# A Runge-Kutta chain beside a mixture of experts: the known terms of a stage move into the product's PSUM bank

## The chip, the cores and the metric

The kernel runs on one core of a Trainium2 chip. The metric is the device time of one execution in microseconds (us). The engines are named as in the profile: PE is the matrix engine, DVE the vector engine, ACT the scalar engine, POOL GpSimd, SP the engine that issues most transfers.

## What is computed

A state (q, p) of 64 batch rows by 512 numbers is carried through 64 steps of a fourth-order Runge-Kutta rule. The 64 x 64 states q that come out are tokens; each goes through a shared feed-forward part and through two of eight experts, and is added to x. The part that the change touches is the derivative, evaluated four times in a step:

```python
def _derivative(q, p, drive, coupling, bias):
    i_couple = jnp.tanh(q) @ coupling.T
    dq = q - q ** 3 / 3.0 - p + drive + i_couple + bias
    dp = EPSILON * (q + ALPHA - BETA * p)
    return (dq, dp)
...
dq1, dp1 = _derivative(q, p, drive, coupling, bias)
dq2, dp2 = _derivative(q + 0.5 * DT * dq1, p + 0.5 * DT * dp1, drive, coupling, bias)
dq3, dp3 = _derivative(q + 0.5 * DT * dq2, p + 0.5 * DT * dp2, drive, coupling, bias)
dq4, dp4 = _derivative(q + DT * dq3, p + DT * dp3, drive, coupling, bias)
q_next = q + DT / 6.0 * (dq1 + 2 * dq2 + 2 * dq3 + dq4)
p_next = p + DT / 6.0 * (dp1 + 2 * dp2 + 2 * dp3 + dp4)
```

Each next stage needs the one before it, so the 256 evaluations form one chain. The feed-forward work hangs on finished tokens and fills the engines beside it.

## The kernel before

The chain runs in 32 tiles of two steps, so a tile has eight stages, i = 0 to 7; k = i mod 4 is the stage within its step. The state lies transposed, 128 partitions by 4 x 64 numbers in f32. The engines are programmed apart, each with its own order written out by hand in `tile_part`, and wait for one another by semaphores. An engine takes its instructions strictly in that order.

**A stage of the chain** goes like this. ACT takes the tanh of the new state and copies it to f16, scaled (`tanh_of`); PE multiplies it with the two halves of the coupling matrix, 32 matmuls (L1047, L1048), and after DVE has written the low half of the tanh (`tanh_rest`, L810) another 16 (L1052). All 48 write one PSUM bank, `ps_rk`; the first has `start=True`. DVE has meanwhile built in `base` everything else that the next state needs, with three operations (`base_of`: L747, L760, L766). One more (`next_state`: L785, or L781 and the clamp L783 where k = 3) adds `ps_rk` times a factor to `base`: that is the next q. POOL computes q - p into `vel` (L512), ACT scales it (L618), POOL adds it to p (L523). Sums for the last stage of a step are gathered on DVE (L744, L769, L794, L798, L802, L804) and POOL (L518, L520).

**Beside the chain**, PE fills each stage with one part of the feed-forward work of the tile before, in program order behind the 48 matmuls: in an even stage an up product (`up_of`, 24 matmuls L1071), in an odd stage a down product (`down_of`, nine matmuls L1085) and three transposes (`turn_of`, L1078, which wait for DVE's `hidden`, L949, which waits for ACT's `gate_of`, L633). In tiles 1 to 7 only the shared part runs (up in stages 0 and 2, down in 3 and 5) and the weights are still being split into halves on ACT, DVE and POOL; from tile 8 two expert jobs fill the other stages. On ACT the scaling of `vel` stands ahead of `gate_of` in stages 1, 3, 5 and 7. On POOL `add_result` (L557) stands behind stages 0 and 2, and `send_rows` (L539, two transfers each) behind stages 2 and 4 in every second (the odd) tile. The list of tokens of the experts (`routing`) is made by small DVE operations spread over the tiles. After the chain, experts alone run for the last 187 us.

## Time and profile before

| | us |
|---|---|
| median of 3 runs | 1388.11 (1387.26 to 1389.01) |
| the profiled execution, its own time | 1387.69 |
| its span in the profile | 1386.0 |
| PE / DVE / ACT / POOL busy | 1230.2 / 1068.4 / 641.0 / 838.6 |

One execution of the core was profiled. The span is from its first to its last instruction. A busy time is what the engine spent in instructions; PE's overlap each other, so that a busy PE isn't one at its peak. Numbers behind an L are lines of the kernel.

### The profile page before, as it was taken

To read this page: it belongs to the slowest core of one execution; us is meant where nothing else is said; L and a number is where in the kernel's file an instruction comes from. 1 tells how busy PE (TensorE), PEld (TensorE's weight loads), DVE (VectorE), ACT (ScalarE), POOL (GpSimd) and SP (SyncE) were. 2 spreads that over 40 slices of the span, in tenths; PEclk is the share of its full clock that TensorE was granted. 3 is DMA by queue.
4 is the path that set the end of the run, shared out by engine and by line. 5 is a ranking of instruction groups with operands and counts; after the bars stand their busy time and mean duration, and the time that the engine had idled before them with its cause. 6 is when DMAs were issued, how large, how long until landed. Compare 5 with 4: busy or idle time off the path is not lost.

```text
span 1386.0 us, 45976 instructions
## 1 busy us (share of the span) xinstructions
PE 1230.2 (89%) x17700; PEld 879.6 (63%) x17700; DVE 1068.4 (77%) x3018; ACT 641.0 (46%) x1662; POOL 838.6 (61%) x1004
## 2 busy tenths in 40 slices
PE   3676667768999999999999999999999999989996
PEld 3555555555677676767676767677777777645553
DVE  7898898898888897889787888888888888631111
ACT  4655555554444544444444544444544454312221
POOL 5666767676666656665666675766666665542222
PEclk9898888899999999999999999999999999999999
DMA  7332324122433334343434343434344334355554
GB/s 250 128 93 93 116 88 131 36 55 55 79 79 63 79 58 94 52 90 58 86 61 94 63 92 54 94 63 89 68 78 78 72 75 64 85 154 83 86 83 62
DMA packets 172357, 117.19 MB, mean 85 GB/s; under 512 B 136112, under 2 KB 144432, under 8 KB 170864
## 3 DMA queue, kind: packets, MB, share of 16 engines
q1 hardware_dynamic: 156016, 76.16, 24.7%
q0 software_dynamic: 16128, 38.09, 13.7%
q8 instruction: 146, 2.39, 0.7%
q14 instruction: 67, 0.55, 0.1%
HBM read 39.95 MB, written 47.00 MB: 63 GB/s over the span
## 4 chain that ended last, share of the span: by engine, by line
PE 58%; DVE 22%; issue 6%; POOL 6%; ACT 6%; DMA 1%; SPq 0%; POOLq 0%; DVEq 0%
PE ps_g L1071 14%; PE ps_u L1071 14%; PE ps_y L1085 10%; PE ps_rk L1047 6%; PE ps_rk L1052 6%; PE ps_rk L1048 6%; POOL expert_rows L539 2%; DVE tanh L760 2%; DVE th L810 2%; DVE arena L319 2%; PE ps_t L1078 2%; DVE q L785 2%; DVE tanh L747 2%; DVE base L766 2%; ACT th L610 1%
## 5 line engine op out<-in xcount | busy, mean ns | idle before, releaser
L1047 PE MATMUL ps_rk<-th,cw 128*128 128x64 f16 x4096 | 282.3, 195 | 99.2 <-ACT th L610 87.8
L1047 PEld LDWEIGHTS ps_rk<-th,cw 128*128 128x128 f16 x4096 | 262.6, 99 | 118.3 <-ACT th L610 96.2
L1085 PE MATMUL ps_y<-arena,ht 128*128 (+3 forms) x1224 | 293.3, 385 | 1.8 <-DVE ht L953 1.6
L1048 PE MATMUL ps_rk<-th,cw 128*128 128x64 f16 x4096 | 282.0, 195 | 0.0
L1071 PE MATMUL ps_g<-arena 128*128 x864 | 261.2, 315 | 12.5 <-issue 6.3
L512 POOL TENSOR_TENSOR vel<-q,p 128x256 f32<-128x256 f32 x256 | 229.2, 895 | 60.5 <-DVE q L785 44.6
L523 POOL TENSOR_TENSOR p<-p,vel 128x256 f32<-128x256 f32 x192 | 143.7, 748 | 196.3 <-DVE base L766 119.0
L1048 PEld LDWEIGHTS ps_rk<-th,cw 128*128 128x128 f16 x4096 | 257.2, 99 | 6.4
L1071 PE MATMUL ps_u<-arena 128*128 x864 | 261.0, 315 | 0.0
L1071 PE MATMUL ps_g<-arena,qp 128*128 128x352 f16 x768 | 233.8, 317 | 0.0
L1071 PE MATMUL ps_u<-arena,qp 128*128 128x352 f16 x768 | 233.4, 317 | 0.0
L608 ACT ACTIVATE tanh<-q 128x256 f32<-128x256 f32 x193 | 74.8, 387 | 269.5 <-DVE q L785 266.7
L1085 PEld LDWEIGHTS ps_y<-arena,ht 128*128 128x128 f16 (+1 forms) x1224 | 114.0, 99 | 122.4 <-issue 11.0
L1052 PE MATMUL ps_rk<-th,cw 128*128 128x64 f16 x4096 | 168.9, 196 | 9.9 <-DVE th L810 9.7
L618 ACT ACTIVATE vel<-vel 128x256 f32<-128x256 f32 x256 | 106.0, 414 | 153.3 <-POOL vel L512 153.2
L949 DVE SCALAR_TENSOR_TENSOR hid<-ps_u,hid 128x352 f32<-128x352 f32 x136 | 70.4, 518 | 112.6 <-ACT hid L633 112.6
L1052 PEld LDWEIGHTS ps_rk<-th,cw 128*128 128x128 f16 x4096 | 143.0, 100 | 12.6 <-DVE th L810 11.8
L810 DVE SCALAR_TENSOR_TENSOR th<-tanh,th 128x256 f16<-128x256 f32 x256 | 107.1, 418 | 46.3 <-ACT tanh L613 45.1
L633 ACT ACTIVATE hid<-ps_g 128x352 f32<-128x352 f32 x136 | 62.4, 459 | 139.5 <-PE ps_u L1071 139.4
L510 POOL TENSOR_TENSOR ref<-q,drv 128x256 f32<-128x256 f32 x64 | 57.2, 894 | 112.9 <-DVE q L783 106.4
L1071 PEld LDWEIGHTS ps_g<-arena 128*128 128x128 f16 x864 | 85.1, 98 | 56.3 <-issue 15.2
L766 DVE SCALAR_TENSOR_TENSOR base<-p,tanh 128x256 f32<-128x256 f32 x256 | 107.9, 421 | 15.8 <-DVE tanh L760 0.9
(138 smaller groups left out, 2281.0 us busy)
## 6 DMA issues: line engine op xcount, KB each, us to landing
arena<-in_up SPq DMA_DIRECT2D x10, 1408.0 KB, 7.5
result<-res SPq DMA_DIRECT2D x33, 256.0 KB, 2.0
drv<-in_drive SPq DMA_DIRECT2D x64, 128.0 KB, 2.2
res<-in_rows SPq DMA_DIRECT2D x32, 256.0 KB, 3.7
arena<-in_down SPq DMA_DIRECT2D x20, 256.0 KB, 5.1
arena<-in_down SPq DMA_DIRECT2D x10, 192.0 KB, 6.1
arena<-expert_rows SPq DMA_TRANSPOSE x72, 4.1
tok<-expert_rows SPq DMA_DIRECT2D x72, 0.5 KB, 1.8
```

The source lines that it names most:

```text
L512: tt(vel[:], q[k][:], p[k][:], ALU.subtract).then_inc(s["v_rdy"], 1)
L523: tt(p[k + 1][:], p[0][:], vel[:], ALU.add).then_inc(s["p_rdy"], 1)
L608: act.activation(tanh, src[:], ACT.Tanh).then_inc(s["tanh_rdy"], 1)
L618: act.activation(vel[:], vel[:], ACT.Copy, scale=STEP[k] * EPS * BETA).then_inc(s["w_rdy"], 1)
L766: stt(base[:], p[k][:], -STEP[k] / BETA, cube, ALU.mult, ALU.add).then_inc(s["base_rdy"], 1)
L810: stt(th[:, 1], tanh, ST, th[:, 0], ALU.mult, ALU.subtract).then_inc(s["tl_rdy"], 1)
L949: stt(hid[:], ps_u[:, 0:H], SH / (SW * SX), hid[:], ALU.mult, ALU.mult).then_inc(s["h_rdy"], 1)
L1047: mm(ps_rk[:, o], lo, th[:, 0, k], start=o == k == 0, stop=False)
L1048: mm(ps_rk[:, o], hi, th[:, 0, k], start=False, stop=False)
L1052: last = mm(ps_rk[:, o], cw[:, 0, k, o * P:(o + 1) * P], th[:, 1, k], start=False, stop=o == k == NC - 1)
L1071: last = mm(ps[:, 0:H], x[:, a, k], weights(P, b, (2 * k + half) * H, H), start=k == 0 and a == b, stop=k == NC - 1 and a == 1)
L1085: last = mm(ps_y[:], ht[0:hn, a, k], weights(hn, b, UP + k * N, N), start=first and k == 0 and a == b, stop=final and k == len(HK) - 1 and ...
```

## The change

- Before the 48 products of a stage, PE now runs one small matmul with `start=True` into the whole bank (`open_bank`: one row by 256 columns). Its values don't matter: DVE overwrites them with the terms of the stage that don't hang on q's cube (`seed`), and the 48 products, all with `start=False` now, add to that. For k = 0 and 3 the terms other than q are gathered ahead in a new tile `given`.
- `base` holds only the cubic term (one operation in place of three), and `next_state` is `ps_rk` minus `base`.
- So that no factor is needed on the bank, the state is kept in units of 2 to the 30th, and the tanh is scaled by the stage's step length.
- `open_bank` waits for the new state (where k = 3 for the value before the clamp) and stands inside the feed-forward work on PE: behind half of an up product, behind the first three of nine matmuls of a down product, or right behind the 48 where there is no such work. `seed` stands on DVE right behind `next_state`.
- The sums of the second-last and the last stage of a step (k = 2 and 3), with the new `given` and the clamp of p, move ahead of `next_state` on DVE. The two sums on POOL move from stage k = 3, behind its `vel`, to stage k = 2, behind its p.

```diff
+                if k < 3:
+                    pool.wait_ge(s["w_rdy"], g + 1)
+                    tt(p[k + 1][:], p[0][:], vel[:], ALU.add).then_inc(s["p_rdy"], 1)
...
+                if k == 2:
+                    pool.wait_ge(s["p_rdy"], pos.tiles(3 * STEPS, 0, 3 * st + 3))
                     tt(p[1][:], p[1][:], p[3][:], ALU.add).then_inc(s["psum3a"], 1)
                     pool.wait_ge(s["psum3a"], t + 1)
                     tt(p[1][:], p[1][:], p[0][:], ALU.subtract).then_inc(s["psum3"], 1)
...
-                stt(cube, cube, 1.0, q[k][:], ALU.subtract, ALU.mult).then_inc(s["cubic_rdy"], 1)
+                stt(base[:], cube, STEP[k], q[k][:], ALU.subtract, ALU.mult).then_inc(s["cubic_rdy"], 1)
...
-                    stt(q[k + 1][:], ps_rk[:], STEP[k] / (SW * ST), base[:], ALU.mult, ALU.add).then_inc(s["q_rdy"], 1)
+                    tt(q[k + 1][:], ps_rk[:], base[:], ALU.subtract).then_inc(s["q_rdy"], 1)
...
+            def seed(pos, i):
...
+                dve.wait_ge(s["swept"], g + 1)
+                if k == 0:
+                    dve.wait_ge(s["q_rdy"], g + 1)
+                    dve.wait_ge(s["given0"], t + 1)
+                    tt(ps_rk[:], q[0][:], given[:], ALU.add).then_inc(s["seed_rdy"], 1)
...
+                else:
+                    dve.wait_ge(s["ref_rdy" if k == 1 else "ref2_rdy"], t + 1)
+                    p_ready(dve, pos, i)
+                    stt(ps_rk[:], p[k][:], -STEP[k] / BETA, ref[:], ALU.mult, ALU.add).then_inc(s["seed_rdy"], 1)
...
+                        sums(pos, i)
+                        if i == STAGES - 1:
+                            given_to_first(pos, 1)
+                        if i == GS - 1 and more:
+                            given_to_first(next_tile(pos), 0)
                         next_state(pos, i)
+                        if i < GS - 1:
+                            seed(pos, i + 1)
...
+                pe.wait_ge(s["seed_rdy"], pos.tiles(GS, 0, i + 1))
                 pe.wait_ge(s["th_rdy"], pos.tiles(GS, 0, i + 1))
...
+            def open_bank(pos, i):
+
+
+                k = i % STAGES
+                if k == 3:
+                    pe.wait_ge(s["next_raw"], pos.tiles(STEPS, 0, i // STAGES + 1))
+                else:
+                    pe.wait_ge(s["q_rdy"], pos.tiles(GS, 0, i + 2))
+                mm(ps_rk[:].rearrange("p k b -> p (k b)"), ones[0:1, :], upper_row, start=True,
+                   stop=False).then_inc(s["swept"], 1)
...
                 for k, (_, hn) in enumerate(HK):
+                    if k == 1 and stage is not None:
+                        open_bank(pos, stage)
```

The order on DVE in stage 3 of an odd tile, before (L760 and L766 build `base`, `hid` is the feed-forward's `hidden`, L781 and L783 are `next_state`, lines on `away` and `cols` belong to the routing):

```order
L760 SCALAR_TENSOR_TENSOR tanh<-tanh,q 128x256 [waits cubic_rdy,qsum]
L926 SCALAR_TENSOR_TENSOR away<-away,code 128x8 [waits route]
L766 SCALAR_TENSOR_TENSOR base<-p,tanh 128x256 [waits half_base,p_rdy]
L949 SCALAR_TENSOR_TENSOR hid<-ps_u,hid 128x352 [waits sg_rdy]
L928 TENSOR_TENSOR away<-away,here 128x8 [waits route]
L781 SCALAR_TENSOR_TENSOR base<-ps_rk,base 128x256 [waits rk_mm,base_rdy]
L783 TENSOR_SCALAR q<-base 128x256 [waits next_raw]
```

and with the change (L811 and L813 finish the step's p, L794 is the new `given`, L765 and L767 are `next_state`, L779 is `seed`):

```order
L747 SCALAR_TENSOR_TENSOR base<-tanh,q 128x256 [waits sq_rdy]
L940 SCALAR_TENSOR_TENSOR here<-away,here 128x8 [waits route]
L942 SCALAR_TENSOR_TENSOR away<-away,code 128x8 [waits route]
L965 SCALAR_TENSOR_TENSOR hid<-ps_u,hid 128x352 [waits sg_rdy]
L944 TENSOR_TENSOR away<-away,here 128x8 [waits route]
L811 SCALAR_TENSOR_TENSOR p<-p,vel 128x256 [waits w_rdy,psum3]
L813 TENSOR_SCALAR p<-p 128x256 [waits psum4]
L794 SCALAR_TENSOR_TENSOR given<-p,drv 128x256 [waits d_rdy,p0_rdy]
L765 TENSOR_TENSOR base<-ps_rk,base 128x256 [waits rk_mm,cubic_rdy]
L767 TENSOR_SCALAR q<-base 128x256 [waits next_raw]
L779 TENSOR_TENSOR ps_rk<-q,given 128x256 [waits given0,q_rdy,swept]
```

Three operations that stood behind `next_state` or weren't there now stand between `hid` and it.

The order on POOL from stage 2 to stage 3 of an odd tile, before (L523 is the p of stage 3, L557 `add_result`, L539 `send_rows`, L512 the `vel` of stage 3, L518 and L520 the two sums):

```order
L523 TENSOR_TENSOR p<-p,vel 128x256 [waits w_rdy,base_rdy,psum1]
L557 DMA result<-y,tok 4224x512 [waits y_free,y_rdy]
L539 DMA expert_rows<-io,idx 33920x521 [waits idx_rdy,rows_rdy,tags_rdy]
L539 DMA expert_rows<-io,idx 33920x521
L512 TENSOR_TENSOR vel<-q,p 128x256 [waits p_rdy,q_rdy]
L518 TENSOR_TENSOR p<-p 128x256
L520 TENSOR_TENSOR p<-p 128x256 [waits psum3a]
```

and with the change:

```order
L526 TENSOR_TENSOR p<-p,vel 128x256 [waits w_rdy,seed_rdy,psum1]
L531 TENSOR_TENSOR p<-p 128x256 [waits p_rdy]
L533 TENSOR_TENSOR p<-p 128x256 [waits psum3a]
L561 DMA result<-y,tok 4224x512 [waits y_free,y_rdy]
L543 DMA expert_rows<-io,idx 33920x521 [waits idx_rdy,rows_rdy,tags_rdy]
L543 DMA expert_rows<-io,idx 33920x521
L511 TENSOR_TENSOR vel<-q,p 128x256 [waits p_rdy,q_rdy]
```

The two sums now stand ahead of the transfers and of the `vel` of stage 3, and the p ahead of them no longer waits for `base`.

The order on PE in stage 3, with the change (before, the nine L1085 stood together):

```order
L1081 MATMUL ps_rk<-th,cw 128x64 x16
L1129 MATMUL ps_y<-arena,ht 128x512 x3
L1093 MATMUL ps_rk<-cw,ones 128x256 [waits next_raw]
L1129 MATMUL ps_y<-arena,ht 128x512 x6
L1120 MATMUL ps_t<-ident,hid 128x128 x2 [waits h_rdy]
L1120 MATMUL ps_t<-ident,hid 96x128
```

Six of nine down matmuls and the transposes now stand behind a wait for the stage's new state.

## Rows read from the trace of the kernel before

**Rows 1.** The page, busy tenths of each engine in 40 slices

```profile
PE   3676667768999999999999999999999999989996
PEclk9898888899999999999999999999999999999999
```

**Rows 2.** Windows: engines' busy us in each stretch (instructions), clock, DMA

```profile
core 0: us, PE busy (x) PEld busy (x) DVE busy (x) ACT busy (x) POOL busy (x), PEclk, DMA share, GB/s
122.00:163.00 41.00, 28.64 (x472) 21.77 (x472) 34.79 (x90) 22.82 (x54) 29.41 (x33) 0.83 0.34 106
...
834.90:870.80 35.90, 35.59 (x544) 26.02 (x543) 32.35 (x96) 17.65 (x50) 21.82 (x26) 1.00 0.36 61
870.90:908.00 37.10, 35.76 (x548) 25.71 (x546) 29.86 (x91) 17.20 (x47) 25.59 (x30) 1.00 0.38 88
```

**Rows 3.** Chain of waits, 700 to 745 us, PE: start, us, pieces

```profile
715.17 1.94 PE ps_y L1085 x9
717.12 0.39 PE ps_t L1078 x3
...
718.91 0.15 PE ps_g L1071
```

**Rows 4.** Groups by line, 359 to 1199 us: busy us, mean ns | idle before

```profile
L518 POOL TENSOR_TENSOR p<-p 128x256 f32<-128x256 f32 x46 | 40.3, 875 | 0.0
...
L520 POOL TENSOR_TENSOR p<-p 128x256 f32<-128x256 f32 x46 | 36.2, 787 | 3.6
...
L794 DVE SCALAR_TENSOR_TENSOR p<-p 128x256 f32<-128x256 f32 x46 | 27.8, 604 | 0.0
```

**Rows 5.** Timeline of DVE, odd tile 23, stage 3: start us, us

```profile
889.29 0.53 DVE L949 SCALAR_TENSOR_TENSOR hid<-ps_u,hid 128x352 f32<-128x352 f32 x1 [2.34 <-ACT hid L633]
...
889.89 0.41 DVE L781 SCALAR_TENSOR_TENSOR base<-ps_rk,base 128x256 f32<-128x256 f32 x1
890.34 0.29 DVE L783 TENSOR_SCALAR q<-base 128x256 f32<-128x256 f32 x1
```

**Rows 6.** Timeline of ACT, the same tile, stages 2 and 3

```profile
881.27 0.41 ACT L618 ACTIVATE vel<-vel 128x256 f32<-128x256 f32 x1
...
888.49 0.42 ACT L618 ACTIVATE vel<-vel 128x256 f32<-128x256 f32 x1 [3.81 <-POOL vel L512]
888.82 0.45 ACT L633 ACTIVATE hid<-ps_g 128x352 f32<-128x352 f32 x1
```

**Rows 7.** Timeline of POOL, the same tile, stages 2 and 3

```profile
882.42 0.79 POOL L523 TENSOR_TENSOR p<-p,vel 128x256 f32<-128x256 f32 x1 [2.18 <-DVE base L766]
...
887.72 0.74 POOL L512 TENSOR_TENSOR vel<-q,p 128x256 f32<-128x256 f32 x1
```

**Rows 8.** Timeline of PE, the same tile, stage 3

```profile
887.19 2.11 PE L1085 MATMUL ps_y<-arena,ht 128*128 128x512 f16 x9
889.87 0.55 PE L1078 MATMUL ps_t<-ident,hid 128*128 128x128 f32 x3 [0.57 <-DVE hid L949]
891.19 0.20 PE L1047 MATMUL ps_rk<-th,cw 128*128 128x64 f16 x1 [0.77 <-ACT th L610]
```

**Rows 9.** Timeline of POOL, even tile 22, stages 2 and 3

```profile
846.87 0.79 POOL L523 TENSOR_TENSOR p<-p,vel 128x256 f32<-128x256 f32 x1 [2.18 <-DVE base L766]
...
848.86 1.29 POOL L512 TENSOR_TENSOR vel<-q,p 128x256 f32<-128x256 f32 x1
```

**Rows 10.** Timeline of ACT, even tile 22, stage 2

```profile
845.72 0.41 ACT L618 ACTIVATE vel<-vel 128x256 f32<-128x256 f32 x1
```

**Rows 11.** Timeline of PE, even tile 22, stage 3 and start of 4

```profile
851.64 2.11 PE L1085 MATMUL ps_y<-arena,ht 128*128 128x512 f16 x9
...
854.39 0.20 PE L1047 MATMUL ps_rk<-th,cw 128*128 128x64 f16 x1 [0.31 <-ACT th L610]
```

**Rows 12.** Windows: one long idle stretch of PE, and the one behind it

```profile
307.10:310.60 3.50, 0.00 (x0) 0.00 (x0) 3.46 (x10) 1.51 (x5) 3.01 (x3) 1.00 0.00 0
311.40:314.80 3.40, 3.40 (x33) 2.01 (x30) 2.48 (x6) 2.19 (x6) 2.85 (x5) 0.51 0.33 124
```

More of the change, by code:

```diff
@@ L34 @@
 SX = 2.0 ** 11
-ST = 2.0 ** 15
+ST = [h * 2.0 ** 22 for h in STEP]
+UNIT = SW * 2.0 ** 22
 SH = 2.0 ** 4
@@ L192, in build @@
         base = sb("base", [P, NC, B])
+        given = sb("given", [P, NC, B])
         vel = sb("vel", [P, NC, B])
@@ L507, in stage @@
                 pool.wait_ge(s["q_rdy"], g + 1)
+                p_ready(pool, pos, i)
+                tt(vel[:], q[k][:], p[k][:], ALU.subtract).then_inc(s["v_rdy"], 1)
                 if k == 0:
@@ L964, in tile_part @@
                     if chain:
[L965 removed]
+                        cubic_of(pos, i, ffn)
                     else:
@@ L980, in tile_part @@
                     if chain:
+                        sums(pos, i)
[3 more added lines that the diff above has]
+                            given_to_first(next_tile(pos), 0)
                         next_state(pos, i)
+                        if i < GS - 1:
+                            seed(pos, i + 1)
+                        elif more:
+                            seed(next_tile(pos), 0)
                     if routed:
@@ L984, in tile_part @@
                     if chain:
-                        sums(pos, i)
+                        late_sum(pos, i)
                         if i == 0:
@@ L1018, in _ @@
             drive_of(Pos(0), 0)
+            given_to_first(Pos(0), 0)
+            seed(Pos(0), 0)
             for n in range(TILES + 1):
@@ L1065, in router, with up_of @@
                 last.then_inc(s["lg_mm"], 1)
-            def up_of(pos, j, x, weights):
+            def up_of(pos, j, x, weights, stage=None):
                 for k in range(NC):
+                    if k == 2 and stage is not None:
+                        open_bank(pos, stage)
                     for a, b in PAIRS:
@@ L1079, in turn_of, with down_of @@
                 last.then_inc(s["ht_mm"], 1)
-            def down_of(pos, j, weights, first=True, final=True):
+            def down_of(pos, j, weights, first=True, final=True, stage=None):
                 pe.wait_ge(s["hts_rdy"], pos.jobs(j) + 1)
                 for k, (_, hn) in enumerate(HK):
+                    if k == 1 and stage is not None:
+                        open_bank(pos, stage)
                     for a, b in PAIRS:
@@ L1136, in tile_part @@
                         chain_of(pos, i)
+                    stage = i if chain and (pos.tile < TILES - 1 or i < GS - 1) else None
+                    busy = ffn and i in (0, 2, 3, 5) or before and i == 1 or experts and i in (4, 6, 7)
+                    if stage is not None and not busy:
+                        open_bank(pos, stage)
                     if ffn and i == 0:
@@ L1143, in tile_part @@
                         router(pos)
-                        up_of(pos, 0, qp, shared(0))
+                        up_of(pos, 0, qp, shared(0), stage)
                         if experts:
@@ L1165, in tile_part @@
                     if experts and i == 4:
-                        expert_up(pos, 0, 2, e[0])
+                        expert_up(pos, 0, 2, e[0], stage)
                     if ffn and i == 5:
@@ L1169, in tile_part @@
                             split_until(pe, 2 * PER)
-                        down_of(pos, 1, shared(1), first=False)
+                        down_of(pos, 1, shared(1), first=False, stage=stage)
                     if experts and i == 5:
@@ L1195, in _ @@
             pe.wait_ge(s["set_up"], 1)
+            for o in range(NC):
+                last = mm(ps_rk[:, o], ones[:], ones[:, 0:B], start=o == 0, stop=False)
+            last.then_inc(s["swept"], 1)
             for n in range(TILES):
```

125 lines of the change are left out of this document (60 added, 65 removed).

## The prediction

> **What bounds the kernel now.** I read the slices of the page first. PE is full in every slice from the ninth to the 34th, and there the clock is granted in full; before that it is busy six or seven tenths [rows 1]. So there are two regimes, and the windows tell them apart [rows 2]. In the early stretch 122 to 163 (tile 3) PE is busy 28.64 of 41 us and DVE 34.79: DVE, with the splitting of the weights on top, sets the pace of tiles 0 to 7. In the late ones PE is busy 35.59 of 35.90 us in the even tile 22 and 35.76 of 37.10 in the odd tile 23. The reader is to see that 24 of the 32 tiles have no PE time to give away, and that DVE, the engine the change relieves, isn't what they wait for. Then I read a late tile on each engine. In the odd one PE's missing 1.3 us lie in stage 3: a wait for `hid` of 0.57 and for the tanh of 0.77 [rows 8]. DVE had stood still for 2.34 us ahead of `hid` [rows 5]; that waited for ACT, which had waited 3.81 us for `vel` from POOL [rows 6]; and POOL was late since its transfers stand ahead of that `vel` [rows 7]. That string, POOL, ACT, DVE, PE, is the tightest place of a tile, and the change touches each link of it.
>
> **What DVE saves.** Three operations go in each step of four stages (`base` took three a stage, cubic term and seed take two, so four fewer; the sum L744 goes into the last seed, one fewer; two on `given` are new), six in a tile. One takes 0.41 us [rows 5]. Six are at most 2.5 us in a tile. In the late tiles this is worth nothing by itself. In tiles 0 to 7 it is worth 8 x 2.5 = 20 us at the most, less whatever the change makes them wait for.
>
> **What the opening matmul costs by its length.** The trace has none with 256 columns. The nearest rows are 0.15 us for 352 columns and 1.94 / 9 = 0.216 for 512 [rows 3]; by columns 256 take 0.11, and between nothing (hidden in a wait) and 0.15 are the bounds. Eight in a tile are 0.87 us. In the 24 late tiles that lies on the path: 21 us.
>
> **What its place costs.** PE can't go past it before the new state is there. In an up stage it has 12 matmuls x 0.15 = 1.8 us of other work first, in a down stage only 3 x 0.216 = 0.65. When DVE is free, the state is there about 0.7 us behind the last of the 48 (`next_state` takes 0.41 [rows 5], and it has to be let go and to report), so stages 1 and 5 lose about nothing. Stages 3 and 7 are another matter, since DVE isn't free.
>
> *Stage 3, odd tile.* The `vel` of stage 2 is scaled at 881.27 + 0.41 = 881.68 [rows 6], but POOL took up the p of stage 3 only at 882.42, held by `base` [rows 7]. With the change it may start when the scaling is done. The earlier openings shift that by some 0.3, so 882.05. Behind it now stand the two sums, 0.88 and 0.79 [rows 4], then the transfers as before, and the `vel` that started 882.42 to 887.72 = 5.30 behind the p [rows 7]. It starts at 882.05 + 5.30 + 1.6 = 888.95 and ends at 889.7. ACT: 0.42 and 0.45 [rows 6], overlapping a little, to 890.5. DVE: `hid` 0.53 to 891.05; then the three that moved in, 0.41, 0.29 and 0.41, to 892.15; then the value before the clamp, 0.41, to 892.6 [rows 5]. Before, that one ended at 890.3. PE opens at 892.65, and still has six down matmuls (1.3) and the transposes (0.39) [rows 3] to do ahead of the next 48: 894.4 where it was 891.19 [rows 8]. **+3.2 us**. Before, those six were done while PE would wait anyway; now they stand behind the wait.
>
> *Stage 3, even tile.* No transfer of rows stands in the way, but the same string: scaling done at 846.13 [rows 10], with the shift p at 846.5 in place of 846.87 [rows 9]. Its `vel` ended 848.86 + 1.29 = 850.15, 3.28 behind the p; now 846.5 + 3.28 + 1.6 = 851.4. ACT to 852.3, `hid` 852.8, the three to 853.85, the next value 854.3, PE again 0.05 + 0.11 + 1.3 + 0.39 later: 856.1 where it was 854.39 [rows 11]. **+1.7 us**.
>
> *Stage 7.* POOL has no transfer here. ACT's gate runs behind the start of the 48 (0.2 + 0.45), `hid` (0.53) ends 1.2 us in, the three end at 2.3, the state is there at 2.7. PE has the 48 (1.4) and three matmuls (0.65) done at 2.05. It stalls 0.65 and opens, **+0.75 us**, in both kinds of tile.
>
> *Stage 6* has four sums and the output add (L958) ahead of `next_state`, in even tiles routing too. I take +0.4 in even, +0.1 in odd tiles (0 to 0.6). The openings of stages 4 to 6 are 0.33; those of 0 to 2 are in the stage 3 terms.
>
> Sum: an even tile +1.7 + 0.33 + 0.4 + 0.75 = 3.2, an odd one +3.2 + 0.33 + 0.1 + 0.75 = 4.4.
>
> **The clock.** The odd stage 3 would leave PE idle from the third down matmul to the opening, some 4.1 us. The trace shows what such a stretch does: PE stood idle from 307.1 to 310.6 at a clock of 1.00, and from 311.4 to 314.8 it was busy all through at 0.51, the lower of the two levels, 1.2 GHz instead of 2.4 [rows 12]. 3.4 us of work at half speed cost 1.7 us. I take that once in each odd tile, 12 x 1.7 = 20 us; the bounds are nothing and twice as much.
>
> **The early tiles.** The gain is at most 20 us. Against it, stage 3 loses up to 2.7 in each of tiles 1 to 7 (the same string stands there), 19 us, and stages without other PE work wait for the seed, which ends later than the tanh. I take +5, between -20 and +19.
>
> A row bears on that last point. The DVE sum L794, both inputs in SBUF, takes 0.60 us in the mean where POOL may be running [rows 4], 0.2 more than one with an input in PSUM [rows 5]. The Trainium skill, SBUF — State Buffer, "Who interferes with whom", says why: such an instruction and a GpSimd one that reads SBUF exclude each other for their whole length. The seeds of k = 1 and 2 have two SBUF inputs and start just when POOL takes up `vel`. By that rule, with half of L512's 0.74 us [rows 7] as the wait, the 29 early stages without other PE work would cost 11 us more.
>
> **The sum** against the profiled execution (1387.69; its span 1386.0; the median is 0.4 higher, so I use them as one): 11 even late tiles x 3.2 = 35, 12 odd ones x 4.4 = 53, tile 8 (no job before it) 2.5, clock 20, early tiles 5. 1387.7 + 115.5 = 1503 us. The 187 us of the tail aren't touched.
>
> **Rivals.**
> - *The clock doesn't fall.* All terms stand but the 20 us: 1483. For it: the 4.1 us stand in dense work, while the early idle stretches stand among others. Against it: none of the stretches over 3.4 us that I looked at in the early part was without a slower one behind.
> - *The string isn't lengthened*, as POOL's sums fit in the time it idled (2.18 us ahead of its p [rows 7, 9]) and DVE, relieved, makes up for the three. Then only the openings stay, 21 us, against up to 20 in the early tiles: 1389, and up to 1409 if those give nothing. Against it: the idle time lies ahead of the p, which ACT holds, and the sums stand behind it.
> - *Faster.* `base` no longer holds the p of stage 3, which starts 0.7 us earlier. If the two sums on POOL were hidden (point of decision: they take less than that 0.7 on the string, not 1.6) and the three DVE operations too, the 1.3 us that odd tiles wait would go (12 x 1.3 = 16) along with 20 in the early tiles, against 21 for openings: 1373. Rows 7 speak against it: nothing stands still between that p and `vel`.
> - *It doesn't do what it says:* `seed` on DVE stands in line for the opening, which in an up stage comes 1.8 us behind the 48, so DVE idles 1.1 us there and is late with the low half of the tanh. That would make every up stage longer by up to 0.5: 24 x 4 x 0.5 = 48 us more, 1551. Against it: the low half is wanted only 3.6 - 1.8 + 0.9 = 2.7 us behind the opening, and DVE has about 1.4 us of work till then.
>
> **How the numbers follow.** 0.58 for the forecast, 0.20 for the clock that stays up, 0.10 for openings alone, 0.06 for faster, 0.06 for the late seeds. The range holds the first two whole, with their bounds: from below no clock term (-20), two thirds of the stage terms (-30) and the early gain (-25), about 1430; from above a second stretch at half clock (+20) and the early loss (+14), about 1540. What a measurement of this kernel can tell from no change is 0.2%, 2.8 us. Faster by more than that 0.06, within it 0.02, slower 0.92.
>
> **What would show it.** In the profile after: DVE about 80 us less busy, PE's group of one-row matmuls 255 with idle time ahead of them that a next-state operation ends, most of it in stage 3; odd tiles of some 43 us where they were 37.1, even ones of 39; `vel` of stage 3 about 1.2 us later behind the stage's start than before; the clock at its lower level once in each odd tile. I'm wrong if the idle time ahead of the opening is short in stages 3 and 7, if the p of stage 3 starts more than 1 us earlier, or if the early tiles shrink by more than 2 us each.

## The result, and the profile after

The changed kernel takes **1591.22 us** (1589.71 to 1594.22), the one before 1388.4: ratio 1.1465 [1.1445, 1.1484], 203 us slower. 1503 was forecast, in a range to 1540. The direction was right, the size was not: 115 us were seen coming, 88 were not. The profiled execution took 1589.71, with a span of 1588.0.

The page of the changed kernel, busy engines and slices:

```profile
PE 1352.1 (85%) x17959; PEld 913.5 (58%) x17959; DVE 1102.4 (69%) x2826; ACT 641.1 (40%) x1662; POOL 828.6 (52%) x1004
...
PE   3777667777899998989898989999898989898997
...
PEclk8787988898999999999999999999999999999999
```

DVE has 192 instructions fewer and yet is busy for 34 us more (1068.4 before). PE has holes in the middle of the run where [rows 1] showed none, and the clock is below full for longer at the start: the trace's clock records hold 75 us at the lower of its two levels in tiles 0 to 7 before, 126 now.

The windows of tile 3, of the even tile 22, of the odd tile 23, and of 3.4 us in tile 23:

```profile
core 0: us, PE busy (x) PEld busy (x) DVE busy (x) ACT busy (x) POOL busy (x), PEclk, DMA share, GB/s
141.30:187.90 46.60, 30.58 (x485) 22.20 (x484) 36.70 (x84) 22.62 (x55) 29.09 (x33) 0.91 0.28 94
972.10:1012.90 40.80, 38.16 (x549) 25.73 (x549) 33.09 (x88) 17.54 (x50) 21.63 (x26) 1.00 0.31 54
1012.90:1057.50 44.60, 40.28 (x557) 27.04 (x558) 30.93 (x84) 17.34 (x47) 25.40 (x30) 0.96 0.33 73
1036.90:1040.30 3.40, 3.40 (x34) 2.55 (x33) 2.26 (x8) 1.35 (x4) 1.44 (x3) 0.50 0.00 0
```

Against [rows 2]: tile 3 grew by 5.6 us, the even tile by 4.9 with 2.6 us of idle PE, the odd one by 7.5 with 4.3. Over all tiles (I take a tile from one clamped state to the next): tiles 0 to 7 end at 369.0, where it was 323.1, **+46**; tiles 8 to 31 take 1032.8 for 876.9, **+156**; the tail is as it was.

Tiles 0 to 7 whole, before, with the change, and in the last run below (columns as above):

```profile
0.00:323.10 323.10, 213.19 (x3684) 163.35 (x3684) 281.54 (x688) 183.05 (x440) 220.31 (x296) 0.88 0.34 108
0.00:369.00 369.00, 248.51 (x3752) 180.94 (x3752) 288.18 (x642) 181.80 (x440) 216.18 (x296) 0.83 0.29 95
0.00:363.00 363.00, 246.07 (x3752) 181.48 (x3752) 271.62 (x642) 185.07 (x440) 214.60 (x296) 0.83 0.29 96
```

DVE was the busiest engine there before, idle for 42 us in all. With the change it is busy for 7 us more and idle for 81: its work hardly grew, it waits.

The odd stage 3, timeline of POOL, ACT, DVE and PE, put together from the four engines' answers (start us, us):

```profile
1025.49 0.73 POOL L526 TENSOR_TENSOR p<-p,vel 128x256 f32<-128x256 f32 x1 [2.13 <-ACT vel L623]
1026.30 0.87 POOL L531 TENSOR_TENSOR p<-p 128x256 f32<-128x256 f32 x1
1027.24 0.79 POOL L533 TENSOR_TENSOR p<-p 128x256 f32<-128x256 f32 x1
1028.19 1.59 POOL L561 DMA_INDIRECT result<-y,tok  x1 [0.16 <-issue]
...
1032.39 0.73 POOL L511 TENSOR_TENSOR vel<-q,p 128x256 f32<-128x256 f32 x1
```

```profile
1033.15 0.42 ACT L623 ACTIVATE vel<-vel 128x256 f32<-128x256 f32 x1 [3.36 <-POOL vel L511]
```

```profile
1033.96 0.53 DVE L965 SCALAR_TENSOR_TENSOR hid<-ps_u,hid 128x352 f32<-128x352 f32 x1 [2.86 <-ACT hid L638]
...
1035.25 0.43 DVE L794 SCALAR_TENSOR_TENSOR given<-p,drv 128x256 f32<-128x256 f32 x1
1035.59 0.42 DVE L765 TENSOR_TENSOR base<-ps_rk,base 128x256 f32<-128x256 f32 x1
```

```profile
1036.07 0.28 PE L1093 MATMUL ps_rk<-cw,ones 1*128 1x256 f16 x1 [3.11 <-DVE base L765]
1036.28 2.14 PE L1129 MATMUL ps_y<-arena,ht 128*128 128x512 f16 x6
...
1038.85 0.26 PE L1076 MATMUL ps_rk<-th,cw 128*128 128x64 f16 x1
```

This is the string of [rows 5 to 8], lengthened link by link as forecast: the two sums stand ahead of the transfers, `vel` comes 19.5 us into the tile for 16.8, three DVE operations stand between `hid` and the state, and the six down matmuls wait behind the opening. Then most of those six run at half clock (the last line of the windows above: 0.50), as [rows 12] suggested. That happened in 11 of the 12 odd tiles.

What the forecast did not have is in the groups by line (mean ns | idle time before, with what ended it):

```profile
L787 DVE SCALAR_TENSOR_TENSOR ps_rk<-p,ref 128x256 f32<-128x256 f32 x128 | 93.8, 733 | 127.5 <-PE ps_rk L1093 124.9 <-POOL p L526 2.6
L779 DVE TENSOR_TENSOR ps_rk<-q,given 128x256 f32<-128x256 f32 x64 | 63.6, 994 | 6.2 <-PE ps_rk L1093 0.8
L783 DVE SCALAR_TENSOR_TENSOR ps_rk<-q,given 128x256 f32<-128x256 f32 x64 | 47.3, 740 | 27.0 <-PE ps_rk L1093 27.0
```

```profile
L1093 PE MATMUL ps_rk<-cw,ones 1*128 1x256 f16 x255 | 72.5, 284 | 127.7 <-DVE base L765 72.7 <-DVE q L769 54.0
```

A seed takes 0.73 to 0.99 us where [rows 5] have 0.41 for such an operation, and DVE stands still 153 us ahead of seeds until PE has opened, while PE stands still 128 us ahead of openings until DVE has the state: each waits for the other, in turn.

The worst one is in tile 3, stage 6 (DVE, POOL and PE of the changed kernel, timeline):

```profile
174.71 3.73 DVE L787 SCALAR_TENSOR_TENSOR ps_rk<-p,ref 128x256 f32<-128x256 f32 x1 [1.06 <-POOL p L526]
```

```profile
174.53 0.72 POOL L528 TENSOR_TENSOR drv<-drv,q 128x256 f32<-128x256 f32 x1
175.22 2.25 POOL L318 TENSOR_TENSOR arena<-arena 128x512 f16<-128x512 f32 x2
177.44 0.71 POOL L511 TENSOR_TENSOR vel<-q,p 128x256 f32<-128x256 f32 x1
```

```profile
178.50 0.20 PE L1076 MATMUL ps_rk<-th,cw 128*128 128x64 f16 x1 [3.11 <-DVE ps_rk L787]
```

The seed lasts 3.73 us, until POOL's four operations in a row are done, and PE waits for it.

### The profile page after: what moved, and what is told of

The parts are those of the page before. It is cut to its first block, busy times and chain, and to the rows that moved or that the text cites. A ratio compares the mean times of both kernels' runs of the same rounds, so it can differ in the third digit from the quotient of the medians.

```text
span 1588.0 us, 46493 instructions
## 1 busy us (share of the span) xinstructions
PE 1352.1 (85%) x17959; PEld 913.5 (58%) x17959; DVE 1102.4 (69%) x2826; ACT 641.1 (40%) x1662; POOL 828.6 (52%) x1004
## 4 chain that ended last, share of the span: by engine, by line
PE 50%; DVE 29%; issue 10%; POOL 7%; ACT 3%; DMA 1%; DVEq 0%; SPq 0%; POOLq 0%
PE ps_g L1113 11%; PE ps_u L1113 10%; PE ps_y L1129 10%; PE ps_rk L1081 4%; PE ps_rk L1076 4%; PE ps_rk L1077 4%; PE ps_rk L1093 4%; DVE ps_rk L787 3%; PE ps_t L1120 2%; POOL expert_rows L543 2%; DVE q L769 2%; DVE base L765 2%; DVE th L826 2%; DVE p L811 2%; DVE base L747 2%
## 5 line engine op out<-in xcount | busy, mean ns | idle before, releaser
L511 POOL TENSOR_TENSOR vel<-q,p 128x256 f32<-128x256 f32 x256 | 210.2, 821 | 360.1 <-DVE q L767 233.8
L1076 PE MATMUL ps_rk<-th,cw 128*128 128x64 f16 x4096 | 299.5, 199 | 38.8 <-DVE ps_rk L779 17.1
L1129 PE MATMUL ps_y<-arena,ht 128*128 (+3 forms) x1224 | 319.0, 393 | 1.8 <-DVE ht L969 1.6
L1076 PEld LDWEIGHTS ps_rk<-th,cw 128*128 128x128 f16 x4096 | 281.2, 102 | 54.1 <-DVE ps_rk L787 16.9
L1077 PE MATMUL ps_rk<-th,cw 128*128 128x64 f16 x4096 | 299.1, 199 | 0.0
L1077 PEld LDWEIGHTS ps_rk<-th,cw 128*128 128x128 f16 x4096 | 274.3, 102 | 8.2 <-issue 1.1
L526 POOL TENSOR_TENSOR p<-p,vel 128x256 f32<-128x256 f32 x192 | 147.1, 766 | 172.2 <-ACT vel L623 169.4
L1081 PE MATMUL ps_rk<-th,cw 128*128 128x64 f16 x4096 | 175.4, 199 | 14.9 <-DVE th L826 14.7
L787 DVE SCALAR_TENSOR_TENSOR ps_rk<-p,ref 128x256 f32<-128x256 f32 x128 | 93.8, 733 | 127.5 <-PE ps_rk L1093 124.9
L1093 PE MATMUL ps_rk<-cw,ones 1*128 1x256 f16 x255 | 72.5, 284 | 127.7 <-DVE base L765 72.7
L1129 PEld LDWEIGHTS ps_y<-arena,ht 128*128 128x128 f16 (+1 forms) x1224 | 105.2, 99 | 110.1 <-issue 11.4
L1081 PEld LDWEIGHTS ps_rk<-th,cw 128*128 128x128 f16 x4096 | 150.1, 102 | 17.2 <-DVE th L826 17.1
L1093 PEld LDWEIGHTS ps_rk<-cw,ones 1*128 1x128 f16 x255 | 23.2, 91 | 219.7 <-DVE q L769 101.4
L769 DVE TENSOR_TENSOR q<-ps_rk,base 128x256 f32<-128x256 f32 x192 | 80.6, 420 | 88.6 <-PE ps_rk L1081 87.7
```

The lines of the kernel that those rows point to most:

```text
L511: tt(vel[:], q[k][:], p[k][:], ALU.subtract).then_inc(s["v_rdy"], 1)
L526: tt(p[k + 1][:], p[0][:], vel[:], ALU.add).then_inc(s["p_rdy"], 1)
L769: tt(q[k + 1][:], ps_rk[:], base[:], ALU.subtract).then_inc(s["q_rdy"], 1)
L787: stt(ps_rk[:], p[k][:], -STEP[k] / BETA, ref[:], ALU.mult, ALU.add).then_inc(s["seed_rdy"], 1)
L1076: mm(ps_rk[:, o], lo, th[:, 0, k], start=False, stop=False)
L1077: mm(ps_rk[:, o], hi, th[:, 0, k], start=False, stop=False)
```

## The experiments

Each run was timed beside the kernel before (1385.6 to 1388.5 in the five groups of runs), and ratios, as well as differences to the kernel before, go by the one beside it; differences to the changed kernel go by its 1591.2. "Late tiles" are 8 to 31; the means of even tiles leave out tile 8, which has no job before it.

| run | us | ratio to before, interval | end of tile 7 | late even / odd tile, us |
|---|---|---|---|---|
| before | 1388.4 | 1 | 323.1 | 35.8 / 37.2 |
| changed | 1591.2 | 1.147 [1.145, 1.148] | 369.0 | 40.8 / 45.1 |
| waits alone, on before | 1415.6 | 1.022 [1.016, 1.027] | 326.1 | 36.8 / 38.7 |
| openings alone, on before | 1453.6 | 1.049 [1.046, 1.052] | 324.0 | 38.0 / 40.5 |
| and a seed, POOL kept off it | 1537.9 | 1.109 [1.104, 1.115] | 365.4 | 39.7 / 42.3 |
| and a seed, POOL beside it | 1624.3 | 1.172 [1.163, 1.180] | 385.0 | 43.8 / 43.7 |
| changed, `vel` behind the seed | 1570.2 | 1.133 [1.130, 1.136] | 356.3 | 40.7 / 44.7 |
| changed, four things mended | 1501.7 | 1.083 [1.075, 1.091] | 363.0 | 39.2 / 39.8 |
| before, transfers later | 1375.7 | 0.993 [0.990, 0.996] | 324.9 | 35.3 / 36.6 |

### Is it the opening's form or length?

One edit makes the opening read all 128 rows:

```diff
-            upper_row = cw[0:1, 0, 0, 0:NC * B]
+            upper_row = cw[:, 0, 0, 0:NC * B]
-                mm(ps_rk[:]..., ones[0:1, :], upper_row, start=True,
+                mm(ps_rk[:]..., ones[:], upper_row, start=True,
```

> The changed kernel, but its opening matmul has 128 rows in place of one, the shape of all other matmuls (still 256 columns). In the trace of the changed kernel an opening takes 0.21 us to the next matmul, and the one ahead of it is held up by 0.1 more. Theory A (the odd shape costs): both go down to what 256 columns take, 0.11 in all, 255 x 0.2 = 51 us less, 1540. Theory B (any matmul that has to wait there for the state costs this, whatever its shape): no change, 1591.

1606.6, ratio 1.158 [1.155, 1.161]: 15 us more, neither of the two. The single row is not what makes it dear; why 128 rows cost more wasn't looked into.

A second opening behind the first:

```diff
+                mm(ps_rk[:]..., ones[0:1, :], upper_row, start=False,
+                   stop=False).then_inc(s["swept"], 1)
```

> The changed kernel with a second opening matmul of the same shape right behind each. It prices one by itself. Theory A (a matmul of one row and 256 columns takes its columns at full clock): 255 x 0.11 = 28 us more, 1619. Theory B (each takes the 0.21 us that the trace shows behind it): 53 us more, 1644. Where the opening stands in a wait that is long anyway, neither shows in full.

1622.6, ratio 1.169: 31 us, 0.12 each. In the trace, PE's timeline around one pair in tile 22:

```profile
999.52 0.31 PE L1114 MATMUL ps_g<-arena,qp 128*128 128x352 f16 x1
999.66 0.31 PE L1114 MATMUL ps_u<-arena,qp 128*128 128x352 f16 x1
999.91 0.28 PE L1093 MATMUL ps_rk<-cw,ones 1*128 1x256 f16 x1
1000.03 0.27 PE L1094 MATMUL ps_rk<-cw,ones 1*128 1x256 f16 x1
1000.23 0.32 PE L1114 MATMUL ps_g<-arena,qp 128*128 128x352 f16 x1
```

From start to start: 0.15 among the up matmuls, 0.25 up to the opening, 0.12 to the second, 0.20 back. The second costs 0.12, close to the 0.11 that I had taken by columns; around it stay 0.10 more on the way in and 0.08 on the way out, which a first one pays as well.

### The openings alone, on the kernel before

The same 255 openings at the same places, nothing seeded:

```diff
+            def open_bank(pos, i):
+                k = i % STAGES
+                if k == 3:
+                    pe.wait_ge(s["next_raw"], pos.tiles(STEPS, 0, i // STAGES + 1))
+                else:
+                    pe.wait_ge(s["q_rdy"], pos.tiles(GS, 0, i + 2))
+                mm(ps_rk[:]..., ones[0:1, :], upper_row, start=True,
+                   stop=True).then_inc(s["swept"], 1)
```

> The kernel before, with the 255 openings of the changed kernel at their places and with their waits, but nothing seeded: the products still begin with a start of their own, and DVE, ACT and POOL are as before. If an opening in PE's stream costs 0.31 us wherever PE is busy (start to start 0.21 behind it and 0.1 ahead, as the trace of the changed kernel shows), the 192 of the late tiles cost 60 us: 1448, a third of the 203 us. If it costs only its columns (0.12, as the second opening did) the time is 1388 + 23 = 1411, and two thirds of the loss are the order of DVE and POOL. If stages 3 and 7 stall at their early place even with DVE's old order, some 15 more on top of either.

> As the run with the openings alone, but PE only waits for the state at those places and no matmul is there. If the break in PE's stream is what costs (the weights of the instruction behind the wait can't be loaded ahead), 192 x 0.2 = 38 us are left: 1426. If the matmul is the whole cost, the kernel before: 1388 to 1392.

The openings give 1453.6, **+68 us**, the waits alone 1415.6, +30. PE's timeline of the run with openings, up stage and stage 3 of tile 22:

```profile
878.04 0.31 PE L1085 MATMUL ps_g<-arena,qp 128*128 128x352 f16 x1
878.19 0.31 PE L1085 MATMUL ps_u<-arena,qp 128*128 128x352 f16 x1
878.44 0.28 PE L1065 MATMUL ps_rk<-cw,ones 1*128 1x256 f16 x1
878.65 0.32 PE L1085 MATMUL ps_g<-arena,qp 128*128 128x352 f16 x1
...
891.14 0.81 PE L1101 MATMUL ps_y<-arena,ht 128*128 128x512 f16 x3
892.41 0.28 PE L1065 MATMUL ps_rk<-cw,ones 1*128 1x256 f16 x1 [0.46 <-DVE base L781]
```

and of the run with the waits alone, the down stages of tile 22 (stage 1 whole, then stage 3):

```profile
859.97 2.31 PE L1099 MATMUL ps_y<-arena,ht 128*128 x9
862.11 0.49 PE L1090 MATMUL ps_t<-ident,hid 128*128 128x128 f32 x3
...
868.82 0.81 PE L1099 MATMUL ps_y<-arena,ht 128*128 128x512 f16 x3
870.54 0.82 PE L1099 MATMUL ps_y<-arena,ht 128*128 128x512 f16 x3 [0.91 <-DVE base L781]
```

I had thought that a wait breaks PE's stream wherever it stands. It does not: with the waits alone the 24 up matmuls take 3.58 us from first start to the product's, the same as before the change, with an opening 3.90. A wait already met costs nothing there; the 30 us, between the two figures of the expectation, are stalls in the down stages, where three matmuls don't cover the way to the new state (0.19 in stage 1, 1.07 in stage 3: 868.82 to 870.54 for what takes 0.65). The opening itself takes 0.32 out of a running stream, and the second one above cost 0.12.

### The order of DVE and POOL

The first of two runs puts all of DVE's later sums behind the new state, the second only those of stages 2 and 6 (shown):

```diff
+                        if i % STAGES == 2:
+                            stt(q[1][:], q[2][:], 2.0, q[1][:], ALU.mult, ALU.add).then_inc(s["qsum"], 1)
+                            next_state(pos, i)
                         sums(pos, i)
...
-                        next_state(pos, i)
+                        if i % STAGES != 2:
+                            next_state(pos, i)
```

> The changed kernel, but on DVE the sums of stages k = 2 and 3, the clamp of p and the new given tiles stand between the next state and the seed, not ahead of the next state (one sum has to stay ahead, since its input is overwritten). Theory A (DVE's order holds the state back): per tile 0.6 us of stall in stage 2, 1.1 in stage 3, 0.4 in stage 6 and 0.8 in stage 7 go, some 2.9 x 24 late tiles = 70 us and 20 in the early ones: 1500. Theory B (POOL holds stage 3, and the seed takes the place of the state as what is late): under 20 us less, 1575 or more.

> The changed kernel with DVE's two later sums of stages 2 and 6 behind the new state instead of ahead of it; those of stages 3 and 7 stay ahead. With all of them behind, stages 2 and 6 of an even tile took 4.55 and 5.07 where they had 6.10 and 5.97, but stages 0 and 4 took 0.45 more each. If the sums of stages 2 and 6 are what that order costs, 24 x 2.4 = 58 us go: 1533. If the next stage's seed is then late by as much as the state was early (the sum that it reads has moved between the two), 1570 to 1580.

1576.5 (1.136 [1.133, 1.139]) and 1587.4 (1.146 [1.142, 1.149]): 15 us less, and no difference clear of noise. The second is the lesson. In even tiles stage 2 fell from 6.10 to 4.55 us and stage 6 from 5.97 to 5.07, as expected, and stage 3 rose from 5.46 to 6.66, stage 7 from 5.07 to 5.60; the odd stage 3 rose by 1.6. The sums have only changed the side of `next_state` on which they stand: the next seed reads them, and the stage after loses most of what theirs won. The gain was not even the 10 to 20 us that the second expectation left.

What they took there (DVE, tile 22, stage 2 of the changed kernel; POOL's two sums run from 985.08 to 986.81):

```profile
984.95 0.41 DVE L801 SCALAR_TENSOR_TENSOR q<-q 128x256 f32<-128x256 f32 x1
985.47 0.76 DVE L804 SCALAR_TENSOR_TENSOR q<-q,drv 128x256 f32<-128x256 f32 x1
986.33 0.76 DVE L807 SCALAR_TENSOR_TENSOR given<-p,q 128x256 f32<-128x256 f32 x1
987.01 0.41 DVE L769 TENSOR_TENSOR q<-ps_rk,base 128x256 f32<-128x256 f32 x1
```

POOL's two sums behind `vel` again:

```diff
+                if k == 3:
+                    tt(p[1][:], p[1][:], p[3][:], ALU.add).then_inc(s["psum3a"], 1)
+                    pool.wait_ge(s["psum3a"], t + 1)
+                    tt(p[1][:], p[1][:], p[0][:], ALU.subtract).then_inc(s["psum3"], 1)
```

> The changed kernel, but POOL's two sums stand behind its vel of stage 3, as before the change. Theory A (the string of my prediction: these sums make vel and with it hid late): 1.6 us less in stage 3 of each of the 24 late tiles, 38 us, 1553. Theory B (in even tiles ACT's gate waits for the up product anyway, only odd tiles gain, and there the sum on DVE that wants both of POOL's is late instead): 0 to 15 us less, 1576 to 1591.

> As the run with DVE's sums of stages 2 and 6 behind the new state, and POOL's two sums behind the vel of stage 3 again, as before the change. If the two costs stand side by side: the run beside it less 20 us. If they are one and the same place of the string, within 5 us of it.

1571.7 (1.133), and together with the DVE order 1571.8 (1.134). POOL's order is worth 16 to 20 us either way (half of the 38 first expected), DVE's 15 with all the later sums moved and nothing with those of stages 2 and 6 alone.

### The place of the opening

```diff
                         last = mm(ps_y[:], ...
                 last.then_inc(s["y_mm"], 1)
+                if stage is not None:
+                    open_bank(pos, stage)
```

> The changed kernel with the opening of stages 1, 3, 5 and 7 behind the whole down product instead of behind its first third; up stages as they are. If the stall of PE ahead of the openings of stages 3 and 7 is lost work (six matmuls, 1.3 us, done behind the wait), each late tile wins 1.3 in stage 3 and 0.65 in stage 7, and stays above before by the rest: 24 x 1.95 = 47 us less, 1544, and the clock stays up in most odd tiles (10 to 20 more, 1530). If what counts is when DVE and ACT are done, PE only waits at another place: within 5 us of the changed kernel's 1591.

1607.1, ratio 1.160 [1.156, 1.163]: 16 us *more*, where 47 less or no change was expected. The clock stayed up (two stretches at the lower level in the late tiles, where there were 13), PE stood still for 72 us ahead of openings where it had been 128, and it still lost. The group of the seed in this run shows where: 

```profile
L787 DVE SCALAR_TENSOR_TENSOR ps_rk<-p,ref 128x256 f32<-128x256 f32 x128 | 69.9, 546 | 195.6 <-PE ps_rk L1093 193.7 <-POOL p L526 1.9
```

DVE now stands still 196 us ahead of these 128 seeds for 127.5. The other way round, all openings of the first eight tiles straight behind the product:

```diff
-                    if stage is not None and not busy:
+                    if stage is not None and (not busy or pos.tile < 8):
                         open_bank(pos, stage)
+                        stage = None
```

> The changed kernel with all openings of the first eight tiles straight behind the product, ahead of PE's other work; later tiles as they are. In those tiles DVE stands still 2.15 us ahead of the seed of stage 1, since PE has 12 matmuls ahead of its opening. If DVE's idle time there is lost, 8 tiles x 2 = 16 us less: 1575. If PE's work is then late instead (it stands 0.5 us ahead of each opening and its product of up is needed a stage later): 1585 to 1595.

1616.9, ratio 1.166 [1.161, 1.172]: 26 us more, again neither of the two, and all of it in those tiles: tile 7 ends at 394.6. PE now stands still for 152 us ahead of openings, for 128. Early costs PE, late costs DVE; neither place is free.

### The seed itself

POOL kept off the seed, on the changed kernel:

```diff
                 p_ready(pool, pos, i)
+                pool.wait_ge(s["seed_rdy"], g + 1)
                 tt(vel[:], q[k][:], p[k][:], ALU.subtract).then_inc(s["v_rdy"], 1)
```

> The changed kernel with one more wait: POOL takes vel = q - p only when DVE's seed is done, so that the two don't read SBUF at the same time. If DVE's seeds are long (0.73 to 1.0 us where one alone takes 0.42) because of POOL, they shorten to 0.45, and the early tiles, in which each stage waits for the seed, win 8 x 8 x 0.3 = 19 us: 1572 or less. If the seeds' length is off the path, vel only comes later and the string of stages 3 and 7 with it, by 0.2 to 0.4 a tile: 1595 to 1605.

1570.2, ratio 1.133: 21 us less, 13 of them by the end of tile 7, by the first of the two expectations. The group with a mean of 733 ns above is now, in this run:

```profile
L788 DVE SCALAR_TENSOR_TENSOR ps_rk<-p,ref 128x256 f32<-128x256 f32 x128 | 62.1, 485 | 127.3 <-PE ps_rk L1094 124.7 <-POOL p L527 2.6
```

Most of its seeds take 0.43 us. The same edit on top of the two orders:

> As the run with both orders back, and POOL's vel behind DVE's seed in every stage. If the collision of seed and vel costs what it gave back alone (21 us, 13 of them in the first eight tiles): 20 us less than the run beside it. All three and the openings (68 us by their run on the kernel before) would then account for the change: about 1388 + 68 + 45 - 13 = 1488. If what is left is far above 1490, something else is lost.

1534.2, ratio 1.107 [1.104, 1.110]: 38 less than with both orders back, nearly twice what the same edit gave alone. That left 149 us over the kernel before, where 100 had been added up; the openings are 68 of them.

So the seed was put on the kernel before, in a form that computes nothing that is used, on top of the openings; DVE's old operations all stay:

```diff
                         next_state(pos, i)
+                        if i < GS - 1 or more:
+                            dve.wait_ge(s["swept"], pos.tiles(GS, 0, i + 1))
+                            dve.wait_ge(s["q_rdy"], pos.tiles(GS, 0, i + 2))
+                            stt(ps_rk[:], q[(i + 1) % STAGES][:], 1.0 / 3.0, base[:], ALU.mult,
+                                ALU.add).then_inc(s["seed_rdy"], 1)
...
+                if pos.tile or i:
+                    pe.wait_ge(s["seed_rdy"], pos.tiles(GS, 0, i))
                 pe.wait_ge(s["th_rdy"], pos.tiles(GS, 0, i + 1))
```

> The kernel before with the openings, and with a DVE operation of the seed's kind (two inputs in SBUF, 256 columns into the product's bank) between new state and the next product, which waits for it; the product still starts afresh, so what it wrote is dropped, and all of DVE's old operations stay. The openings alone gave 1453.6. If the seed's place on the path is what is left of the loss, it adds 60 to 100: 1515 to 1555, half of it in the first eight tiles. If the seed is hidden beside tanh, only 255 operations more on DVE: 1454 to 1465.

> As the run beside it, but POOL begins its operation on the new state only when the DVE one is done. If POOL reading SBUF at the same time is what makes the seed long, most of what the seed added goes, above all in the first eight tiles: 20 us less or more. If not, equal or a few us slower, since vel is later.

1624.3 with POOL beside it (1515 to 1555 was expected), 1537.9 with POOL's work on the new state behind it. The groups of the seed, in the first and in the second run:

```profile
L985 DVE SCALAR_TENSOR_TENSOR ps_rk<-q,base 128x256 f32<-128x256 f32 x255 | 190.3, 746 | 167.5 <-PE ps_rk L1072 161.7
```

```profile
L989 DVE SCALAR_TENSOR_TENSOR ps_rk<-q,base 128x256 f32<-128x256 f32 x255 | 119.5, 469 | 161.6 <-PE ps_rk L1076 155.4
```

The mean falls from 746 to 469 ns, and 86 us go, though 255 x 0.28 is only 71 and POOL is later in every stage. That a long seed delays everything queued behind it on DVE would explain the rest; it wasn't measured by itself. And what stays above the openings alone is **84 us**, for a seed of 0.47 us that mostly meets nobody: 41 in tiles 0 to 7 and 42 in the late tiles (1.6 and 1.8 in each); DVE is held for 155 us ahead of the seeds by the openings. This doesn't tell the seed's place from its length: 255 operations came on top of DVE's old ones, and DVE is busy for 1155 us where it was 1063 with the openings alone, 92 more. The last run below, with DVE relieved, tells more of that.

### The transfers, and a faster kernel

```diff
-                    if before and i == 2:
+                    if before and i == 3:
                         add_result(pos, -1)
-                    if chain and pos.tile - 1 in FIRST_OF[1:] and i in (2, 4):
+                    if chain and pos.tile - 1 in FIRST_OF[1:] and i in (3, 4):
```

> The kernel before, with the transfer of results and of the first rows that POOL issues in stage 2 moved to stage 3, behind the vel of that stage. In odd tiles they hold vel for 4.8 us and PE waits 1.35 us for what follows from it. If POOL's transfers are what makes the odd tile 37.2 and the even one 35.8: 12 x 1.35 = 16 us less, 1371. If the late transfers hold up the next job's rows instead: 1388 or above.

> The changed kernel with POOL's transfers of stage 2 behind the vel of stage 3, the move that won 10 us on the kernel before. An odd late tile takes 44.6 to 45.1 us here, an even one 40.8, where it was 37.2 and 35.8. If the transfers, stacked on POOL's two sums, make that difference: 12 x 2.9 = 35 us less and the clock stays up in most odd tiles, 1556 or less. If the stall is DVE's own: 1580 to 1591.

On the kernel before 1375.67, ratio 0.9927 [0.9898, 0.9955]: **10 us faster**, of the 16 expected, and the one version that beats both. Its odd stage 3 is 4.75 us for 7.08, and stage 4, which now has the transfers, 5.28 for 3.97. POOL's `vel` of that stage (odd tile 23) now waits for the state and not for transfers:

```profile
876.12 0.79 POOL L523 TENSOR_TENSOR p<-p,vel 128x256 f32<-128x256 f32 x1 [2.18 <-DVE base L766]
877.34 0.97 POOL L512 TENSOR_TENSOR vel<-q,p 128x256 f32<-128x256 f32 x1 [0.44 <-DVE q L785]
```

On the changed kernel it gave 27 us, 1563.7 (1.128 [1.125, 1.131]), and left 4 stretches at the lower clock in the late tiles for 13.

> The changed kernel with DVE's sums of stages 2 and 6 behind the new state, POOL's two sums behind the vel of stage 3, vel behind the seed, and POOL's transfers of stage 2 in stage 3. Three of these gave 1534. The transfers gave 27 us on the changed kernel and 10 on the one before: between 1507 and 1524 if they add up. What stays above 1376, the kernel before with the same transfers, is the openings (68) and the seed between state and product: 130 or more. Below 1450 the scheme itself would be cheap and its surroundings the whole loss.

1501.7: 89 us of the 203 undone, and still 126 above the kernel before with the same transfers. Its late tiles 22 and 23 have full clock and PE busy nearly throughout (columns as in the windows above):

```profile
917.30:956.60 39.30, 38.12 (x550) 25.83 (x550) 29.58 (x89) 18.02 (x50) 20.94 (x26) 1.00 0.33 56
956.60:996.40 39.80, 38.52 (x557) 25.95 (x557) 27.80 (x84) 17.61 (x47) 24.91 (x30) 1.00 0.35 82
```

This run also bears on the question of place or length. DVE is now busy for 999 us, 58 less than in the kernel before with the same transfers (1057), and the seeds are mostly 0.43 us long. Of the 126 us, 68 are the openings by their own run. Some 58 are left (an estimate, as the two were not measured in one kernel), and 38 of the 126 lie in tiles 0 to 7 (363.0 for 324.9), where the openings alone cost 1. DVE is less busy there than before (271.6 for 281.5 in the windows of the result), so its load can't be what costs them. Nor is it the order of its sums: with all the later ones behind the new state tile 7 ended at 370.5, against 369.0. By exclusion that leaves the new hand-overs, in which PE waits for DVE's seed and DVE for PE's opening; a run that takes away them alone was not made.

## Why the prediction was right, and where it was wrong

- **What bounds the kernel**: right. In the late tiles DVE's relief brought nothing, and PE's additions counted.
- **The odd stage 3, and the clock**: right link by link, with a start that was wrong. The `vel` comes 6.9 us behind the p for 5.3, the 1.6 of POOL's two sums; from `hid` to the end of L765 it is 2.05, as summed; from the opening to the product of stage 4 2.78 for 1.8, of which the lower clock has the 1.0. But the p that starts it all came 1.1 us later in the tile (12.6 for 11.5) where 0.4 earlier was said, since the stages ahead had grown. So that product starts 5.65 us later in the tile (1038.85 - 1012.9 = 25.95, for 891.19 - 870.9 = 20.3) = 3.2 as forecast + 1.0 clock + 1.4 that came from the stages ahead. In the even tile it was 3.1 (22.4 for 19.3), where 1.7 was said. Of the signs, the idle time ahead of openings lies in stage 3 (2.0 of 3.0 us in a late tile), but stage 7 has 0.3 for the 0.65; and `vel` of stage 3 comes 3.7 us behind the state of stage 2, not 1.2 more than the 4.2 of before: the delay sits ahead of that state.
- **Stage 2**: missed. I saw the operations moved ahead of `next_state` as a cost in stages 3, 6 and 7 only. In stage 2 of tile 22 DVE's two with SBUF inputs met POOL's two sums, 0.76 each for the 0.41 that I used. In even tiles stage 2 took 6.10 us for 4.34, and stage 6 5.97 for 4.92, where 0.4 was said. The openings alone changed neither.
- **The opening by its length**: the term mis-sized first. 0.11 was taken, from columns; a first opening costs 0.31 to 0.32 in a running stream, and in the run on the kernel before the late tiles took 65 of the 68 us (941.9 for 876.9), where the rival with openings alone had 21. The stalls that their places bring are in the 65, some 28 by the run with the waits alone.
- **The late tiles together**: counted by tile (rows above) an even tile lost 5.0 for 3.2, an odd one 7.8 for 6.1: 11 x 1.8 + 12 x 1.7 + 4 for tile 8 = 44 of the 88 us missed. Openings and stage 2 make them up between them; no run tells the two apart in the changed kernel.
- **The early tiles**: +46 for +5, the other half. This is the step that failed outright. I named the wait for the seed as the end of the seed against that of the tanh, gave it no number, and let it vanish beside DVE's saving. The saving didn't come either: DVE stood idle for 81 us there, for 42. The runs on the kernel before give 1 us for the openings there and 41 more with a seed that POOL is kept off; with four things mended the changed kernel is still 38 above the one before. PE waits for DVE, which waits for PE's opening. The lower clock had 126 us there for 75; how much of the +46 that is, no run separates.
- **Seed against `vel`**: I had the mechanism, but priced it at half of one `vel` as the wait, in 29 early stages, 11 us, and left it outside the sum. On the changed kernel keeping the two apart gave 21 us, with the other orders mended 38, on the kernel before 86. The seeds take 0.73 to 1.0 us in the mean of their three kinds, 3.73 beside a row of four POOL operations, and 0.43 kept apart. The Trainium skill, SBUF — State Buffer, "Who interferes with whom", has a DVE instruction with two SBUF inputs and a GpSimd one that reads SBUF exclude each other for their whole length. The traces agree.
- **DVE 80 us less busy**: wrong, 34 more. The 192 instructions fewer are right, but many are longer: with `vel` behind the seed DVE is busy for 1028 us, 41 less than before, and with all four things mended for 999, 69 less.
- **The rivals**: the clock didn't stay up; the string was lengthened; nothing was faster. The late seeds rival (1551, chance 0.06) was nearest in size: it had DVE idle 1.1 us for the opening of an up stage, and DVE does idle there, 1.8 us ahead of the seed of stage 1 in late tiles. That the size was near is luck: the low half of the tanh, which it made late, held PE for 5 us in all the late tiles, where it had 48.

The account of the 203: openings 68; a seed between state and product 84, or some 58 where DVE is relieved; collision, orders and transfers, of which 89 could be undone, many of them overlapping. With the 84 these are more than 203, since the runs on the kernel before keep all of DVE's old operations; how much fewer operations gave back was not measured by itself. Nor was it settled which part of the 84 is PE waiting for the seed and which is DVE's other work delayed by its wait for the opening. A version without openings wasn't tried, so their price stands with the scheme.

## What to carry to other kernels

An operation put into the hand-over between two engines has to be priced by its place, and not by its length alone: a seed of 0.43 us that needs one engine's opening and gates the other's next product left the kernel some 58 us slower, openings and most of the contention aside, though DVE was busy for 58 us less. Price a small matmul in a full stream by its neighbours' spacing and not by its columns (0.32 for 0.12 here), and of two orders ask first whether the moved work only changes sides of the same wait. And look for what blocks the tightest string already: moving three transfers behind one POOL operation won 10 us where the change lost 203.

## What the hardware showed that I had not expected

- A wait in PE's stream that is already met cost nothing: 3.58 us for the up product with it and without.
- A 256-column matmul of other operands between up matmuls added 0.32 us; one right behind it 0.12.
- A DVE operation with both inputs in SBUF lasted 3.73 us while POOL worked without a pause, nearly nine times the 0.43 that it takes alone.
- With PE waiting more, the lower clock came more often: tiles 0 to 7 had 75 us of it before, 126 with the change. But a higher clock alone says little: with the openings behind the down products 2 stretches of 13 were left in the late tiles, and the kernel was slower all the same.
